# Decoder layer with attention, cross-attention and experts: another plan table for the attention streams, and the joint stage with its padding rows from SyncE and its loads reordered

**Profiler page.** One profiled execution on the slowest core, in us unless ns is written; L12 is line 12 of the kernel. 1 busy time (PEld: TensorE's weight loads), 2 busy tenths in 40 slices (PEclk: granted clock), 3 DMA queues, 4 the chain that ended last, 5 costly groups with the idle time before them and its releaser, 6 DMA issues. The chain is left out here.

```text
span 2907.1 us, 50069 instructions
## 1 busy us (share of the span) xinstructions
PE 2222.9 (76%) x13868; PEld 1532.2 (53%) x13869; DVE 1451.5 (50%) x4515; ACT 959.7 (33%) x2012; POOL 644.2 (22%) x689
## 2 busy tenths in 40 slices
PE   2767787787778778677877878778856884799997
PEld 1434445454444545454454545445435773677776
DVE  4535545453545545354554535355335775455554
ACT  0223333333333333333323333233315552233332
POOL 0001001010100101010010101011012667576666
PEclk8558887877888787777879687777777897899999
DMA  4242222423222232422223242322014544344443
GB/s 110 47 66 60 38 59 37 77 61 54 59 37 59 37 71 55 65 59 37 59 37 64 46 71 62 45 59 30 16 32 140 164 160 146 119 143 139 133 138 105
DMA packets 150226, 217.96 MB, mean 75 GB/s; under 512 B 24734, under 2 KB 92368, under 8 KB 150096
## 3 DMA queue, kind: packets, MB, share of 16 engines
q1 hardware_dynamic: 129360, 160.79, 26.8%
q0 software_dynamic: 20736, 55.83, 5.6%
HBM read 125.01 MB, written 91.46 MB: 74 GB/s over the span
## 5 line engine op out<-in xcount | busy, mean ns | idle before, releaser
L584 ACT ACTIVATE probs<-scores_t 128x512 f32<-128x512 f32 (+1 forms) x896 | 438.6, 534 | 839.2 <-PE scores_t L858 525.1
L685 DVE CUSTOM_DVE_ANT_0 scratch<-scores,row_mask 128x128 f32<-128x128 f32 (+3 forms) x1024 | 469.1, 488 | 459.8 <-PE scores L842 453.9
L842 PE MATMUL scores<-k_stack,q_stack 50*128 50x128 f32 (+3 forms) x1024 | 315.7, 489 | 268.5 <-DMA k_stack<-stack_dram 169.3
L528 POOL TENSOR_SCALAR rstd<-mean_var 128x4 f32<-128x4 f32 x32 | 7.3, 228 | 1805.9 <-DVE mean_var L656 1805.9
L842 PEld LDWEIGHTS scores<-k_stack,q_stack 50*128 50x128 f32 x1024 | 154.0, 223 | 454.9 <-issue 216.5
L852 PE MATMUL scores_t<-q_stack,k_stack 52*128 52x512 f32 (+3 forms) x1024 | 219.3, 433 | 86.4 <-ACT probs L584 75.1
L869 PE MATMUL outs<-probs,v_ones 128*32 128x512 f32 (+3 forms) x2048 | 211.7, 513 | 0.9 <-ACT probs L584 0.9
L852 PEld LDWEIGHTS scores_t<-q_stack,k_stack 52*128 52x128 f32 x1024 | 108.5, 204 | 173.7 <-ACT probs L584 106.6
L1741 POOL DMA_INDIRECT e_base<-partial,e_rows x144 | 138.9, 965 | 59.4 <-issue 45.9
L577 ACT CAST feat_hi<-work 128x512 fp32r<-128x512 f32 x128 | 72.9, 587 | 231.5 <-PE work L811 231.5
L1797 DVE TENSOR_TENSOR e_hidden<-e_silu,e_ups 128x256 f32<-128x256 f32 x144 | 60.6, 421 | 160.8 <-ACT e_silu L1772 160.8
(11 more groups left out here) (282 smaller groups left out, 5240.0 us busy)
## 6 DMA issues: line engine op xcount, KB each, us to landing
stack_dram<-qk SPq DMA_DIRECT2D x64, 512.0 KB, 3.8
q_stack<-stack_dram SPq DMA_DIRECT2D x192, 128.0 KB, 6.9
k_stack<-stack_dram SPq DMA_DIRECT2D x192, 128.0 KB, 7.4
e_rows<-regions SPq DMA_DIRECT2D x144, 129.5 KB, 2.1
x_in<-in_x SPq DMA_DIRECT2D x16, 512.0 KB, 3.9
x_res<-in_x SPq DMA_DIRECT2D x16, 512.0 KB, 5.6
x<-x_out SPq DMA_DIRECT2D x32, 256.0 KB, 2.2
f_x_in<-x SPq DMA_DIRECT2D x16, 512.0 KB, 5.2
```

Of the source, the lines that this page charges most:

```text
L584: act.activation(bank_of(probs, it, exp_done, n)[:, 0:width], bank_of(scores_t, it, exp_done, n)[:, 0:width], ACT.Exp).then_inc(exp_done.s ...
L685: dve.tensor_tensor_reduce(out=scratch[:, s, 0:w], in0=scores[s][:, 0:w], in1=row_mask[:, T - w:T], scale=1.0, scalar=LOWEST, op0=ALU.add, ...
L842: pe.matmul(bank[:, 0:w], q_stack[base:base + MAX_ROW, pair, t * P:(t + 1) * P], k_stack[base:base + MAX_ROW, pair, 0:w], start=True, stop ...
```

**Old kernel.**

| what | before |
|---|---|
| median of three runs | 2904.73 us |
| the profiled execution's own time | 2908.95 us |
| its span in the profile | 2907.1 us |
| TensorE (PE) busy | 2222.9 us, 76% |
| VectorE (DVE) busy | 1451.5 us, 50% |
| ScalarE (ACT) busy | 959.7 us, 33% |
| GpSimd (POOL) busy | 644.2 us, 22% |
| granted TensorE clock, mean | 0.815 of full speed |

**Computes.**

```python
x = x + attn(layernorm(x))          # 16 batches of 512 tokens, D = 256, 16 heads of 16, LoRA, ALiBi, causal
x = x + xattn(layernorm(x), ctx)    # 64 context rows of 192 for each batch
x = x + ffn(layernorm(x))           # 8192 tokens

# ffn
scores = softmax(x_flat @ router_w)
_, sel = top_k(scores + expert_bias, 2)           # 2 of 8 experts
top_scores = take_along_axis(scores, sel)
...
for e in range(8):
    y_e = (silu(routed @ w1[e]) * (routed @ w3[e])) @ w2[e]
...
shared = (silu(x_flat @ sw1) * (x_flat @ sw3)) @ sw2
return shared + out_experts
```

**Patch.**

`TIMES` and `SHIFTS` get other numbers, and in `ORDER["K"]` two pairs change places. In the joint stage the constants come behind the first loads, ScalarE and VectorE split the first weights later, the next weights are loaded one split ahead, the padding rows of the regions are stored by 16 direct transfers of SyncE in place of 16 indirect ones of GpSimd, and VectorE makes the list of tiles ahead of the last split.

```diff
-          ("turn_x1", 0, 0), ("cross_keys", 1, 1), ("cross_values", 0, 0), ("queries", 0, 1),
-          ("turn_x", 0, 0), ("outputs", 0, 0), ("project", 0, 1), ("turn_max1", 0, 0),
+          ("turn_x1", 0, 0), ("cross_keys", 1, 1), ("queries", 0, 1), ("cross_values", 0, 0),
+          ("outputs", 0, 0), ("turn_x", 0, 0), ("project", 0, 1), ("turn_max1", 0, 0),
...
 TIMES = {
-    "C": [2.9, 3.7, 8.7, 12, 24.9, 29.9, 36.6, 43.7, 50.1, 56.7, 63.3, 70, 75.5, 78.2,
-          83.1, 83.8, 89, 91.5, 96.1, 96.9, 99.4, 101.6, 103.9, 108.5, 113.4, 115.3, 116.3, 120,
-          121.6, 124.7, 127.7, 130.8],
+    "C": [-1.1, 1.4, 5.2, 11.2, 21.1, 31.7, 37.2, 44.2, 53.5, 57.3, 68.3, 70.7, 73.8, 77.6,
+          84.8, 87.7, 88.7, 88.8, 90.5, 94, 96, 99.1, 100.3, 105.3, 109, 111.6, 113.5, 120,
+          122, 124.8, 127.3, 134.5],
...
-    "S": [7.1, 9.8, 15.9, 18.3, 18.7, 24.3, 27.5, 31.5, 34.9, 38.3, 41.7, 44.2, 47.6, 51.3,
-          54.7, 58.1, 61.2, 64.3, 69.6, 73.7, 76.9, 80.2, 81, 83.7, 85.2, 88.9, 92.7, 96.4,
+    "S": [-0.5, 7, 11, 16.7, 21.4, 29, 32, 34, 37, 39.7, 43.3, 47, 47.1, 51.3,
+          54, 56.2, 59.6, 64.7, 65.2, 70.7, 72.9, 78.1, 79.5, 79.8, 87.8, 93, 98.9, 99.9,
...
-    "K": [-18.1, -10.1, 4.1, 5.4, 30.6, 32.4, 36, 38.9, 42.8, 46.4, 50.1, 53.7, 57.4, 61.1,
-          62, 64.2, 68.9, 77.3, 81.7, 84.5, 86.4, 109.2, 117.5, 125.6, 128.9, 138, 144.5, 149.7,
-          157.6, 162.5],
+    "K": [0, 4.9, 5.5, 7.8, 33.1, 34.5, 37.7, 38.2, 41.7, 45.7, 50.7, 56.7, 59.6, 62.4,
+          66.5, 67.6, 70, 76, 82.8, 85, 85.9, 108.1, 114.8, 120.3, 131.1, 136.8, 145, 156.9,
+          166.4, 171.8],
...
-    "N": [8.2, 18, 20.4, 24.4, 32.2, 41.6, 46, 48.4, 48.8],
-    "M": [6.3, 8.4, 10.5, 10.8, 12, 14.6, 21.4, 24.1, 26.2],
+    "N": [6.9, 15.7, 19, 22, 22.7, 36, 40.1, 48.1, 52.1],
+    "M": [11.1, 12, 14.1, 17, 19.9, 22.1, 24.3, 26.6, 26.9],
...
             load_x(0)
-            consts = ((eye[:], a["eye"]), (router[:], a["router_w"].rearrange("(c p) e -> p c e", p=P)),
+            sp.dma_start(eye[:], a["eye"]).then_inc(eye_loaded, 16)
+            load_x(1)
+            load_weights(0)
+            consts = ((router[:], a["router_w"].rearrange("(c p) e -> p c e", p=P)),
...
             for dst, src in consts:
                 sp.dma_start(dst, src).then_inc(c_loaded, 16)
-            load_weights(0)
-            for u in range(1, XB):
+            for u in range(2, XB):
                 load_x(u)
-            sp.wait_ge(pad_tiles_ready, 1)
...
             for s in range(LAST_SLOT):
+                if s == 4:
+                    store_pad_tiles()
                 n = split_at(s)
-                if n is not None:
-                    load_weights(n)
+                if n is not None and n + 1 < NE - 1:
+                    load_weights(n + 1)
...
             load_weights(NE - 1)
+            sp.wait_ge(pads_ready, 1)
+            for j in range(RK):
+                row = sp.value_load(pad_no[0:1, j:j + 1], min_val=0, max_val=PAD_ROWS)
+                sp.dma_start(regions[bass.ds(row, P), :], rows[0][:, j % E, :]).then_inc(pads_stored, 16)
+            sp.wait_ge(pads_stored, 16 * RK)
...
-            pool.wait_ge(pads_ready, 1)
-            for j in range(RK):
-                pool.indirect_dma_start(regions, bass.IndirectOffsetOnAxis(pad_no[:, j:j + 1], 0),
-                                        rows[0][:, j % E, :], None).then_inc(pads_stored, 16)
...
-            dve.wait_ge(c_loaded, 16 * 12)
-            dve.tensor_copy(before_bf[:], before).then_inc(consts_ready, 1)
-            dve.tensor_copy(next_row[0][:], region_start[:, :, 0:E])
-            split(0)
             for s in range(LAST_SLOT):
+                if s == UP - 2:
+                    dve.wait_ge(c_loaded, 16 * 11)
+                    dve.tensor_copy(before_bf[:], before).then_inc(consts_ready, 1)
+                    dve.tensor_copy(next_row[0][:], region_start[:, :, 0:E])
...
-            split(NE - 1)
```

More of the change, by code:

```diff
@@ L92 @@
 TIMES = {
[15 rows of a table removed]
[15 rows of a table added]
     "V": [144]}
-SHIFTS = {"actK": 0.6, "dveM": -0.1, "actC": 0.7, "actX": 0.3, "dveK": 0.3, "dveN": -8.1, "dveR": 15.1, "actS": 1.6, "dveC": -6.7, "actW": -4.8, "dveW": -2, "actN": -2.9, "poolC": 0.2, "poolX": -0.7, "actM": 5.4, "dveX": -0.5, "poolR": 4.7, "poolS": 2.8, "poolK": -4.1, "actR": 0.9, "poolM": 9.4, "poolN": -1}
+SHIFTS = {"dveK": 0.7, "actS": -8.6, "actN": -3.9, "poolC": 4, "dveX": 1.2, "dveW": -1, "dveM": 1.3, "poolM": -6.4, "dveR": 5.6, "actM": -6.8, "poolS": -1, "actX": 1.3, "dveC": 2.5, "actW": 2.9, "poolN": 3, "poolW": -3, "poolR": 0.7, "poolK": 0.4, "dveN": 1, "actC": -0.1, "actR": 0.1, "poolX": -4.6}
 def make_plan(engine):
@@ L1074 @@
 STORE = 21
+FIRST_SPLIT = 7
 TOP, SCORES, CHOICE, RANKS, PLACES, SCATTER = 15, 16, 17, 19, 20, 21
@@ L1160, in route_and_share @@
         c_loaded = sem("f_c_loaded")
+        eye_loaded = sem("f_eye_loaded")
         consts_ready = sem("consts_ready")
@@ L1207, in split_at @@
         def split_at(s):
-            return s // RQ + 1 if s % RQ == RQ - 1 and s // RQ + 1 < NE - 1 else None
+            return (s - FIRST_SPLIT) // RQ if (s - FIRST_SPLIT) % RQ == 0 and FIRST_SPLIT <= s < FIRST_SPLIT + RQ * (NE - 1) else None
         block = ctx.enter_context(nc.Block())
@@ L1222, in load_weights, with store_pad_tiles @@
                   .then_inc(w_loaded, 16)
+            def store_pad_tiles():
+                sp.wait_ge(pad_tiles_ready, 1)
+                sp.dma_start(regions[PAD_ROWS:, :].rearrange("(n p) d -> p n d", p=P), rows[RB - 1][:])\
+                  .then_inc(pad_tiles_stored, 16)
+                for n in range(2):
+                    at = TOKENS + n * PAD_TILES * P
+                    sp.dma_start(partial[at:at + PAD_TILES * P, :].rearrange("(n p) d -> p n d", p=P),
+                                 rows[RB - 1][:, :, 0:D]).then_inc(pad_tiles_stored, 16)
             def load_x(u):
@@ L1234, in _ @@
                       (dest[0][:], a["dest"]), (pad_dest[:], a["pad_dest"]), (part_no[:], a["part_no"]))
-            assert len(consts) == 12
+            assert len(consts) == 11
             for dst, src in consts:
                 sp.dma_start(dst, src).then_inc(c_loaded, 16)
-            load_weights(0)
-            for u in range(1, XB):
+            for u in range(2, XB):
                 load_x(u)
-            sp.wait_ge(pad_tiles_ready, 1)
[L1242 to L1247, removed]
             for s in range(LAST_SLOT):
+                if s == 4:
+                    store_pad_tiles()
                 n = split_at(s)
-                if n is not None:
-                    load_weights(n)
+                if n is not None and n + 1 < NE - 1:
+                    load_weights(n + 1)
                 u = unit_at(s, STORE)
@@ L1265, in _ @@
             pool.memset(ones_bf[:], 1.0).then_inc(consts_ready, 1)
-            pool.wait_ge(c_loaded, 16 * 12)
             pool.memset(rows[RB - 1][:, :, 0:D + 2], 0.0)
-            pool.tensor_copy(rows[RB - 1][:, :, D + 2].bitcast(U32), pad_dest[:, 1]).then_inc(pad_tiles_ready, 1)
             for s in range(LAST_SLOT):
+                if s == RSTD + 1:
+                    pool.wait_ge(c_loaded, 16 * 11)
+                    pool.tensor_copy(rows[RB - 1][:, :, D + 2].bitcast(U32), pad_dest[:, 1])\
+                        .then_inc(pad_tiles_ready, 1)
                 u = unit_at(s, RSTD)
@@ L1289, in _ @@
                             rows[g % RB][:, q, :], None).then_inc(scattered[g % RB], 16)
-            pool.wait_ge(pads_ready, 1)
-            for j in range(RK):
-                pool.indirect_dma_start(regions, bass.IndirectOffsetOnAxis(pad_no[:, j:j + 1], 0),
-                                        rows[0][:, j % E, :], None).then_inc(pads_stored, 16)
             pool.wait_ge(pad_tiles_stored, 3 * 16)
-            pool.wait_ge(pads_stored, 16 * RK)
             for n in range(RB):
@@ L1516, in _ @@
             dve.sem_inc(pads_ready, 1)
-            filled = x_in[1][:].rearrange("p q (a j) -> p (q a) j", j=TOKENS // P)
+            for n in (4, 5):
+                dve.wait_ge(y_stored[n], 16 * len(range(n, UNITS, XB)))
+            filled = x_in[4][:].rearrange("p q (a j) -> p (q a) j", j=TOKENS // P)
             link(dve.tensor_tensor(tiles, free[:], region_start[:, :, 0:E], ALU.subtract))
@@ L1532, in _ @@
             for k in range(2):
-                passed = x_in[0][:].rearrange("p q d -> p (q d)")[:, 0:PASS_TILES * E]\
+                passed = x_in[5][:].rearrange("p q d -> p (q d)")[:, 0:PASS_TILES * E]\
                     .rearrange("p (j e) -> p j e", e=E)
@@ L1548, in _ @@
                 link(dve.tensor_copy(where[:, 1, at], tile_expert))
+            split(NE - 1)
         @block.tensor
@@ L1618, in down @@
                     ins.then_inc(downs_ready, 1)
-            pe.wait_ge(c_loaded, 16 * 12)
-            pe.wait_ge(consts_ready, 2)
+            pe.wait_ge(eye_loaded, 16)
             for s in range(LAST_SLOT):
```

(3 more changed lines are left out.)

**Forecast.** The prediction took three places, each bound by a wait and not by an engine's busy time: 19 + 9 + 20 = 48 us off 2904.73, thus 2857 us, with a range of 2815 to 2890 us.

**Outcome.** The edit cost 0.73% of the run time.

| what | before | after |
|---|---|---|
| median | 2905.55 us (6 runs, 2902.43 to 2912.40) | 2930.36 us (6 runs, 2918.11 to 2935.62) |
| the profiled execution | 2908.95 us, span 2907.1 us | 2918.11 us, span 2916.0 us |
| TensorE busy | 2222.9 us, 76% | 2241.1 us, 77% |
| VectorE busy | 1451.5 us | 1463.1 us |
| GpSimd busy | 644.2 us | 631.4 us |

The ratio of the times is 1.0073 (95% interval 1.0049 to 1.0098): slower by 0.7%. The forecast was 2857 us. The profiled execution of after is the fastest of its six, so its span shows less of the loss than the medians do.

What follows compares the result with a forecast made beforehand.

Steps and rivals of the forecast that it cites:

- Attention: Attention, sixteen batches: the wait of `back` for `last_outputs`, 3.5 us a batch, shrinks by 1.3 us; about 20 us, least certain.
- The rival that was named: Earlier `columns` 0 and VectorE's changed order add 2.5 us a batch, 40 us in all, ending at 2917 us; slower: 0.06.
- The start of the joint stage: VectorE's first statistics can start some 8 us earlier, cutting TensorE's idle time of 23.48 us there; 9 us.
- The end of the joint stage: Padding on SyncE instead of GpSimd runs beside the scatters, so the hand-over to the experts comes earlier; 19 us.

**Why the prediction was wrong.**

The forecast was 2857 us, 48 us faster; measured were 2930.4 us, 25 us slower, outside the range of 2815 to 2890 us. Two of its three terms went the way it said, the third had the wrong sign.

**Attention: forecast 20 us faster, measured 76.8 us slower.** This is the step that failed. With the new table (`ORDER`, `TIMES`, `SHIFTS`) and the old joint stage the kernel took 2982.1 us against 2905.3 us; with the old table and the new joint stage it took 2853.6 us. The forecast compared the order of pieces on TensorE alone, saw that a `columns` piece would fill the wait for `last_outputs`, and took 1.3 us a batch for it. That wait did go, but the forecast took the rest of the batch as unchanged and never laid VectorE's order beside GpSimd's.

**The main cause that the runs showed**, about half of the 76.8 us, lies there: a VectorE scaling that stands still during a GpSimd add. The new table puts VectorE's four scalings of `x_res` into `x_norm` almost back to back, right when GpSimd adds the bias to `x_out` (2.38 us for 128x1024). The scaling that meets the add lasts up to 2.43 us in place of 0.41 us, the row maxima behind it come late, and TensorE waits 4.4 us in that place. The old table has row maxima, which read PSUM, and a statistic of `x_in` on VectorE during the add, all at their usual time, and its slowest scaling of `x_res` was 0.41 us. Moving the whole add to a place some 15 us later in the batch, with nothing else changed, took the kernel from 2930.4 to 2890.8 us: 39.6 of the 76.8 us. In the profiled executions it took TensorE's idle time of 12 batches from 369.0 to 345.9 us, where the old table has 348.1 us, so all of the idle time that the new table had added was gone. Cutting the add to a quarter gave 2870.6 us under the new table and nothing under the old one (2851.7 against 2853.6 us).

The Trainium skill, "SBUF — State Buffer", section "SBUF: two separate sides", says that VectorE and GpSimd share a pair of ports; that a GpSimd instruction and a VectorE instruction in a 2-port perf mode, or one with two SBUF inputs, contend for it; and that the one that starts first has it for the whole instruction while the other is blocked. The trace agrees in the times: three scalings took 3.24 us with the 2.38 us add among them and 1.22 us without it. In which mode the scaling ran no run here shows.

**Why 2 us of wait cost 2.6 us a batch.** The wait on TensorE shrank by 2.0 us (4.4 to 2.4) when the add moved, and 39.6 us over 15 batches that have this add and the scalings together are 2.6 us a batch. Part of the rest is the clock right behind the wait. In one batch the same 15 matmuls took 3.58 us at a granted clock of 0.50 (the lower level, 1.2 GHz) behind the wait of 4.4 us, and 1.93 us at 1.00 (2.4 GHz) behind the wait of 2.3 us. Over 12 batches the matmuls of `w_xk` and `w_xq` that stand there took 136.1 us in the changed kernel, 108.4 us with the add moved and 108.5 us with the add cut to a quarter. With the quarter add this came through: TensorE's busy time as a whole fell by 28.2 us, its idle time by 15.5 us, and the batch by 3.7 us. With the add moved it did not, in the one execution that was profiled: the other matmuls took 31.9 us more, and the batch fell by 1.6 us only. Why the low level came over those stays open.

**The rival that was named.** The prediction's other side was that the earlier `columns` 0 and the changed order on VectorE would add 2.5 us a batch of waits for transfers and row maxima, and end at 2917 us. Both waits came. That for row maxima grew from 74.8 to 96.2 us in 12 batches, 1.8 us a batch, and it is the one behind the main cause. That for transfers was 5.2 us a batch, for the running maxima to land in `q_stack`. But it took the place of the 3.5 us for `o_tok` and some 2.7 us for `probs`: when the last `columns` piece was moved forward, on top of the moved add, the wait fell from 5.1 to 0.7 us a batch and the kernel only from 2890.8 to 2882.0 us, intervals overlapping. And with `last_outputs` and `back` ahead of it again, in the new table, the kernel got slower, 2966.3 us. So the rival named both waits and the right direction; the one for row maxima carried the cost that the runs could show, and the one for transfers next to none. The size was low: 4.2 us a batch came in the profiled executions against 2.5 us.

**What stays open.** 37 us, nearly half of the table's cost, between 2890.8 us with the add moved and 2853.6 us with the old table (28 us by the ratios to the kernel before). The new head of the batch in the old table gave 2873.8 us, which may be 20 us of it or none. In the profiled runs TensorE's work of 12 batches took 1228.5 us busy with the add moved and 1197.4 us with the old table, 31 us more for the same matmuls at a mean clock of 0.80 in both, while its idle time was alike (345.9 and 348.1 us). One 128x512 matmul of the cross-attention scores (`xq_hi`, `xk_lo_heads`) took 512 ns on average there and 440 ns with the old table, one of the output projection (`w_xo_hi`, `feat_lo`) 282 and 388 ns. So the rest looks like a matter of which pieces fall into the stretches at the low clock; that is argued, not shown.

**The start of the joint stage: forecast 9 us, and the middle: forecast nothing.** The stage gave 51.7 us by the medians where 28 us were forecast. In the traces 55.8 us divide so: the first transposition came 9.9 us behind the first load in place of 20.3 us (10.4 us, as forecast); from there to the first matmul of the shared expert another 3.7 us were saved (10.9 in place of 14.6 us), where ScalarE had stood still for 7.1 us ahead of a split of weights (2199.51 us); and the run from that matmul to the last of the stage took 203.5 us in place of 226.0 us. This last term of 22.5 us was missing: TensorE was busy 14.6 us less and idle some 8 us less. The hand-over below makes up the remaining 19 us. Before, ScalarE stood still for the weights it was to split, in the middle of the stage, and VectorE stood behind it (waits in the middle of the joint stage of the kernel before):

```profile
DVE up_lo L1376 <- ACT down_hi L1306: 27.1, 6, 6.2
ACT up_hi L1305 <- DMA raw_down<-in_w_down: 26.5, 5, 6.3
```

With the weights loaded one split ahead neither wait is in the list of after, and TensorE's granted clock there rose from 0.90 to 0.96. That the order of the loads brought the 22.5 us is read from these waits; no run changed it alone. The forecast read the changed order of the loads as a matter of the stage's start alone.

**The end of the joint stage: forecast 19 us, measured 19.2 us**, TensorE's idle time there falling from 55.80 to 36.56 us. SyncE had issued its 16 padding transfers by 2481.6 us, and GpSimd its last scatter by 2483.4 us, so they ran side by side as the forecast had them.

**What to carry to other kernels.**

When a change reorders work on several engines, lay the orders of VectorE and GpSimd beside each other as well: here an fp32 scaling from SBUF to SBUF that met a GpSimd add ended only with it, 2.43 us in place of 0.41 us, while row maxima read from PSUM and a statistic read from SBUF passed the same add at their usual 0.55 and 0.42 us. What such a meeting costs depends on what stands behind the scaling on VectorE and who waits for that. A wait in front of a batch that goes away often hands its place to the next one, so it should be priced by what would then come last. When loads are issued a step earlier, look for the waits on them in the middle of the stage and not only at its start.

**What the runs showed of the hardware.**

In the new table with `last_outputs` and `back` put first again (2966.3 us), VectorE did nothing for 5.86 us before its first operation of the batch, with no releaser in the profile; in the kernel before the same gap was 2.35 us (VectorE in that kernel, and then in the kernel before):

```profile
889.30 0.26 DVE L696 RECIPROCAL o_sum<-work 128x16 f32<-128x16 f32 x1 [5.86 <-issue]
```

```profile
845.61 0.26 DVE L696 RECIPROCAL o_sum<-work 128x16 f32<-128x16 f32 x1 [2.35 <-issue]
```

The operand was ready: TensorE had ended `last_outputs` at 883.2 us. In that kernel the 16 DMA engines were busy with the stacks until about 888 us. From 883 to 887 us only the queue of the data had packets; one packet of the instruction queue lies between 887 and 888 us:

```profile
q1 hardware_dynamic: 237, 0.22, 65.8%
q14 instruction: 1, 0.01, 1.9%
```

It looks as if the engine waited at the turn of its loop for instructions that came behind the stack loads. That would explain why pieces put there did not fill the gap. No run tested it.
